# A cross-attention block: head outputs turned by way of memory, score maxima turned by VectorE

## The diff under test

The turn of the maxima moves from TensorE and ScalarE to VectorE, which turns blocks of 32x32; a unit's split maxima are stored by one DMA and loaded by six in place of two. A unit's raw outputs, with each denominator repeated over eight rows, go to memory by one store; once a batch eight loads bring numerators and denominators back with features on partitions, VectorE takes the reciprocals and GpSimd multiplies. The projection moves from the first unit of a batch to its third, and its weights are loaded in the same order of rows. The four parts of the K split move from one in each unit to two in the second and two in the third. In the feed-forward layer the last batch's outputs come in after the second batch.

```diff
-    MX_STEP, O_STEP, OT_STEP, Y_STEP = 3, 4, 8, 11
+    INV_STEP, Y_STEP = 3, 9
...
-        mx_neg = sb("mx_neg", [P, 2, HG * QT], fp32)
-        mx_t = sb("mx_t", [HG * QT, 2, P], fp32)
-        mx_bf = sb("mx_bf", [HG * QT, 2, PARTS, P], bf16)
+        mx_neg = sb("mx_neg", [P, 2, 32], fp32)
+        mx_t = sb("mx_t", [P, 2, 32], fp32)
+        mx_bf = sb("mx_bf", [P, 2, PARTS, 32], bf16)
...
+        od = sb("od", [P, 2, S], fp32)
+        o_num, o_den = od[:, 0, :], od[:, 1, :]
+        w_o2 = work[:, w0:w0 + D]
...
-        mx_scr = nc.dram_tensor("mx_scr", [2, HG * QT, PARTS, P], bf16, kind="Internal").ap()
+        mx_scr = nc.dram_tensor("mx_scr", [2, P, PARTS, 32], bf16, kind="Internal").ap()
+        mx_rows = mx_scr.rearrange("b (a j) n i -> b n j a i", a=P // 32)
...
+        o_scr = nc.dram_tensor("o_scr", [2, G, P, S], fp32, kind="Internal").ap()
...
                 sp.dma_start(mx_scr[par], mx_bf[:, par, :, :]).then_inc(mx_stored, 16)
                 sp.wait_ge(mx_stored, 16 * (u + 1))
                 for hb in range(2):
-                    sp.dma_start(q2_op[half(hb, 0, PARTS), slot, :, :].rearrange("a r (t q) -> a (r t) q", t=QT),
-                                 mx_scr[par, PR * QT * hb:PR * QT * (hb + 1), :, :].rearrange("j a q -> a j q")).then_inc(mx_loaded, 16)
+                    for n_ in range(PARTS):
+                        sp.dma_start(q2_op[half(hb, n_, n_ + 1), slot, :, :].rearrange("o r (t a i) -> o (r t) a i", t=QT, i=32),
+                                     mx_rows[par, n_, PR * QT * hb:PR * QT * (hb + 1), :, :].unsqueeze(0)).then_inc(mx_loaded, 16)
...
+            def store_o(u):
+                sp.wait_ge(o_done, u + 1 + 4)
+                if u % G == 0 and u >= 2 * G:
+                    sp.wait_ge(od_loaded, 16 * HD * (u // G - 1))
+                sp.dma_start(o_scr[u // G % 2, u % G], o_raw[:, u % 2, :]).then_inc(o_stored[u % 2], 16)
+            def load_o(n_):
+                for p in range(2):
+                    sp.wait_ge(o_stored[p], 16 * G // 2 * n_)
+                sp.wait_ge(oT_ready, n_)
+                heads = o_scr[(n_ - 1) % 2].rearrange("g (h n r) s -> (g h) n r s", h=HG, n=4)
+                for d in range(HD):
+                    sp.dma_start(od[NH * d:NH * (d + 1), :, :], heads[:, 0:2, d, :]).then_inc(od_loaded, 16)
...
-                    sp.wait_ge(o_done, G * i + g + 1)
+                    store_o(u - 1)
                     if g == 0:
                         sp.wait_ge(k_stored, 48 * (i + 1))
                     load_unit(i, g)
+                elif u:
+                    store_o(u - 1)
                 if u + 1 < G * B:
                     load_max(u + 1)
+                if u > G and u % G == 1:
+                    load_o(u // G)
...
+            store_o(G * B - 1)
+            load_o(B)
...
+                link(nc.gpsimd.memset(v_op[:, lo:hi, :, :, HD:2 * HD], 1.0))
...
+            def normalise(n_):
+                pool.wait_ge(o_inv_ready, n_)
+                pool.wait_ge(y_ps, n_)
+                nc.gpsimd.tensor_tensor(oT, o_num, o_den, ALU.mult).then_inc(oT_ready, 1)
...
-                if g == 1:
+                if g == 3:
...
-                normalise(u, (g - 1) % G)
...
+                if g == 2 and i:
+                    normalise(i)
+                if g == 3:
...
-                if i + 2 < B:
-                    split_k(i + 2, g)
+                if i + 2 < B and g in (1, 2):
+                    split_k(i + 2, 2 * g - 2)
+                    split_k(i + 2, 2 * g - 1)
...
-                    if t == O_STEP + LOOK:
-                        take_turned(i, g, ring_bank(("o", g)))
-                    if g == 0 and t == OT_STEP + LOOK:
-                        take_oT(i, ring_bank(("b",)))
-                    if g == 1 and t == Y_STEP + LOOK - KT:
+                    if g == 2 and t == Y_STEP + LOOK:
                         take_y(i, ring_bank(("y",)))
-                    if t == MX_STEP + LOOK and not (last and g == G - 1):
-                        take_max(G * i + g + 1, ring_bank(("m", g)))
...
+            def turn_max(u):
+                dve.wait_ge(mx_ready, u + 1)
+                if u > 1:
+                    dve.wait_ge(mx_split, 4 * (u - 1))
+                nc.vector.transpose(mx_t[:, u % 2, :], mx_neg[:, u % 2, :]).then_inc(mx_ev, 1)
...
+                if c == 0 and pos:
+                    turn_max(G * i + g - 1)
...
+            def invert(n_):
+                dve.wait_ge(od_loaded, 16 * HD * n_)
+                nc.vector.reciprocal(o_den, o_den).then_inc(o_inv_ready, 1)
+            def normalise_last():
+                dve.wait_ge(o_inv_ready, B)
+                dve.wait_ge(y_ps, B)
+                nc.vector.tensor_tensor(oT, o_num, o_den, ALU.mult).then_inc(oT_ready, 1)
...
+                    if g == 2 and t == INV_STEP and i:
+                        invert(i)
...
-            normalise(B * G, G - 1, PV_BANK)
-            take_oT(B, PV_BANK)
-            take_x(2)
-            take_y(B, PV_BANK)
-            norm_last()
-            finish(0)
-            scale_last()
-            for i in range(0, B // 2 - 2):
-                for k in (1, 2):
-                    b = 2 * i + k
-                    take_x(b + 2, k % 2)
-                    finish(b, k % 2, i + k // 2)
+            for b in range(B - 3):
+                take_x(b + 2)
+                finish(b)
+                if b == 1:
+                    invert(B)
+                    normalise_last()
+                if b == 2:
+                    take_y(B, PV_BANK)
+                    norm_last()
+                if b == 3:
+                    scale_last()
...
-                    if t == MX_STEP and not final:
-                        ring_free(("m", g), i)
-                        turn_max(G * i + g + 1, (g + 1) % 2, ring_bank(("m", g)))
-                    if t == O_STEP:
-                        ring_free(("o", g), i)
-                        turn_o(G * i + g, (g - 1) % 2, ring_bank(("o", g)))
-                    if g == 0 and t == OT_STEP:
-                        ring_free(("b",), i)
-                        turn_back(i, ring_bank(("b",)))
-                    if g == 0 and t == Y_STEP:
+                    if g == 2 and t == Y_STEP:
...
-                turn_o(B * G, 1, PV_BANK)
                 widen(1)
-                turn_back(B, PV_BANK)
-                turn_x(2)
-                narrow(0)
-                project_o(B, PV_BANK)
-                widen(2)
-                for b in range(1, B - 3):
+                for b in range(0, B - 3):
                     turn_x(b + 2)
                     narrow(b)
+                    if b == 2:
+                        project_o(B, PV_BANK)
```

More of the change, by code:

```diff
@@ L96, in flamingo_block @@
             ORDER += [("s", g_, t_ + 2, 0), ("s", g_, t_ + 2, 1)]
[L97 to L103, removed]
+            if g_ == 2 and t_ == Y_STEP:
                 ORDER.append(("y",))
@@ L168, in flamingo_block @@
         half_neg = sb("half_neg", [P, B * QT], fp32)
-        one_neg = sb("one_neg", [P, QT, HG], fp32)
         ln_sum = sb("ln_sum", [P, B * QT], fp32)
@@ L219, in flamingo_block @@
         w0 = 0
-        oT = work[:, w0:w0 + S]
+        od = sb("od", [P, 2, S], fp32)
+        o_num, o_den = od[:, 0, :], od[:, 1, :]
+        w_o2 = work[:, w0:w0 + D]
         w0 = w0 + S
@@ L234, in flamingo_block @@
         o_raw = work[:, o_rest:o_rest + 2 * S].rearrange("p (b s) -> p b s", b=2)
-        o_q = work[:, o_rest + 2 * S:o_rest + 2 * S + QT * D].rearrange("p (t d) -> p t d", t=QT)
+        oT = work[:, o_rest + 2 * S:o_rest + 3 * S]
         blT_pj = sb("blT_pj", [RANK, D], fp32)
-        o_inv = sb("o_inv", [P, QT, HG], fp32)
         inv_s = sb("inv_s", [P, 4], fp32)
@@ L325, in flamingo_block @@
         mx_split = sem("mx_split")
-        mxT_ps = sem("mxT_ps")
         mx_ev = sem("mx_ev")
@@ L333, in flamingo_block @@
         o_done = sem("o_done")
-        o_turned = sem("o_turned")
-        o_norm = sem("o_norm")
-        oT_ps = sem("oT_ps")
+        o_stored = [sem(f"o_stored{p}") for p in range(2)]
+        od_loaded = sem("od_loaded")
+        wo2_loaded = sem("wo2_loaded")
+        o_inv_ready = sem("o_inv_ready")
         oT_ready = sem("oT_ready")
@@ L346, in flamingo_block @@
         work_set = sem("work_set")
-        o_ev = sem("o_ev")
         y_ev = sem("y_ev")
@@ L517, in load_max @@
                 if u > 1:
-                    sp.wait_ge(mx_loaded, 32 * (u - 1))
+                    sp.wait_ge(mx_loaded, 96 * (u - 1))
                 sp.wait_ge(mx_split, 4 * (u + 1))
@@ L534, in load_ffn, with load_wo @@
                 sp.dma_start(a_pj, io["L0_ffn_A_proj"]).then_inc(weights_loaded, 16)
+            def store_o(u):
[10 more added lines that the diff above has]
+                    sp.dma_start(od[NH * d:NH * (d + 1), :, :], heads[:, 0:2, d, :]).then_inc(od_loaded, 16)
+            def load_wo():
+                for d in range(HD):
```

(67 more changed lines are left out.)

## What the kernel has to compute

```python
def reference(x, ctx_1024, mask_SxS2_fk0, g_xattn, g_ffn, ...):
    # inside the attention, per head (q from layernorm(x), k and v from ctx_1024):
    scores = jnp.einsum('bhqd,bhkd->bhqk', q, k) / math.sqrt(HEAD_DIM)
    scores = scores + attn_mask[None, None, :, :]
    attn = jax.nn.softmax(scores, axis=-1)
    ctx = jnp.einsum('bhqk,bhkd->bhqd', attn, v)
    return ctx @ Wo + bo
    ...
    x = x + jnp.tanh(g_xattn[0]) * _L0_xattn_ref(_layernorm(x, axis=-1), ctx_1024, ctx_1024, mask_SxS2_fk0, ...)
    x = x + jnp.tanh(g_ffn[0]) * _L0_ffn_ref(_layernorm(x, axis=-1), ...)
    return x
```

## Where the time went without the edit

| what | value |
|---|---|
| time, median of 3 runs | 659.16 us (658.68 to 660.21) |
| profiled execution, its own time | 661.62 us |
| its span | 659.3 us |
| TensorE busy (matmuls) | 622.4 us, 94% |
| VectorE busy | 549.2 us, 83% |
| ScalarE busy | 547.4 us, 83% |
| GpSimd busy | 278.1 us, 42% |
| DMA moved | 77.52 MB, mean 118 GB/s |

### Its profile

How to read it: one execution, slowest core, us unless ns; L and a number is a source line. 1 busy time by engine, 2 the same in 40 slices (tenths; PEclk the granted TensorE clock), 3 DMA queues, 4 the chain that set the end, 5 groups by cost and what they waited for, 6 DMA issues and landing times.

```text
span 659.3 us, 17025 instructions
## 1 busy us (share of the span) xinstructions
PE 622.4 (94%) x6822; PEld 268.3 (41%) x6822; DVE 549.2 (83%) x652; ACT 547.4 (83%) x1092; POOL 278.1 (42%) x490
## 2 busy tenths in 40 slices
PE   6979989999999999999999999999999999999998
PEld 4746543333333333333333333333333333333487
DVE  7966768999999999999999999999999999964041
ACT  5746658999999999999999999999999999996553
POOL 3045325564275428443834383438342722260100
PEclk9989989999999999999999999999999999998899
DMA  8999982454624262426342624262425242000001
GB/s 302 312 333 354 319 324 53 104 143 94 174 57 108 59 173 57 106 58 172 61 108 55 166 55 114 53 176 51 104 52 127 52 102 51 3 3 1 1 25 42
DMA packets 47354, 77.52 MB, mean 118 GB/s; under 512 B 9871, under 2 KB 32439, under 8 KB 47274
## 3 DMA queue, kind: packets, MB, share of 16 engines
q1 hardware_dynamic: 45140, 71.27, 40.7%
q10 hardware_dynamic: 2134, 5.14, 2.5%
HBM read 49.54 MB, written 26.53 MB: 115 GB/s over the span
## 4 chain that ended last, share of the span: by engine, by line
PE 58%; DVE 18%; ACT 8%; SPq 7%; issue 5%; DMA 4%; POOLq 0%; DVEq 0%; POOL 0%; ACTq 0%
PE ps L1364 24%; DVE mx_part L1041 16%; PE ps L1346 13%; PE ps L1298 12%; ACT pt L898 7%; PE ps L1404 2%; PE ps L1417 2%; SPq L438 2%; DMA k_scr<-mask_q 1%; PE ps L1323 1%; SPq L458 1%; DMA q_ops<-q_scr 1%; DMA q_scr<-q_first 1%; DVE mx_neg L1048 1%; PE ps L1386 1%
## 5 line engine op out<-in xcount | busy, mean ns | idle before, releaser
L1041 DVE TENSOR_REDUCE mx_part<-ps 128x2 f32<-128x800 f32 (+1 forms) x512 | 482.3, 988 | 44.8 <-PE ps L1298 34.4
L898 ACT ACTIVATE pt<-ps 128x512 f32<-128x512 f32 (+1 forms) x832 | 451.9, 596 | 54.1 <-PE ps L1346 40.8
L1364 PE MATMUL ps<-pt,v_op 128*32 128x256 f32 (+1 forms) x3328 | 269.7, 396 | 7.8 <-issue 7.8
L1298 PE MATMUL ps<-k_op,q_ops 54*128 54x400 bf16 (+1 forms) x1024 | 174.3, 337 | 0.4 <-DMA q_ops<-q_scr 0.4
L1346 PE MATMUL ps<-q_ops,k_op 54*128 54x256 bf16 (+1 forms) x1664 | 164.5, 276 | 6.1 <-ACT pt L898 1.8
L1364 PEld LDWEIGHTS ps<-pt,v_op 128*32 128x32 f32 (+1 forms) x3328 | 66.8, 108 | 102.3 <-ACT pt L898 52.4
L1346 PEld LDWEIGHTS ps<-q_ops,k_op 54*128 54x128 bf16 (+1 forms) x1664 | 57.1, 96 | 103.5 <-ACT pt L898 82.2
L1298 PEld LDWEIGHTS ps<-k_op,q_ops 54*128 54x128 bf16 x1024 | 49.5, 93 | 121.2 <-issue 59.7
L641 POOL CAST mx_bf<-mx_t 8x128 bf16<-8x128 f32 x32 | 9.0, 282 | 185.4 <-ACT mx_t L864 174.2
L663 POOL TENSOR_TENSOR o_inv<-work,one_neg 128x8 f32<-128x8 f32 x32 | 52.8, 1649 | 21.3 <-ACT work L879 18.7
L610 POOL CAST k_pool<-k_pool 128x1601 bf16<-128x1601 f32 x7 | 10.7, 1523 | 55.0 <-DMA k_pool<-k_scr 47.5
(11 more groups left out here) (165 smaller groups left out, 442.9 us busy)
## 6 DMA issues: line engine op xcount, KB each, us to landing
k_scr<-k_pool SPq DMA_DIRECT2D x24, 400.2 KB, 5.5
k_op<-k_scr SPq DMA_DIRECT2D x64, 150.1 KB
k_op<-k_scr SPq DMA_DIRECT2D x64, 100.1 KB
v_scr<-v_op SPq DMA_DIRECT2D x8, 768.0 KB
q_ops<-q_scr SPq DMA_DIRECT2D x128, 48.0 KB
v_in<-v_scr SPq DMA_DIRECT2D x8, 768.0 KB
k_pool<-k_scr SPq DMA_DIRECT2D x7, 800.5 KB, 7.6
work<-in_ctx ACTq DMA_DIRECT2D x6, 768.0 KB
```

Of the source, the lines that this page charges most:

```text
L898: act.activation(pt[0:r, slot, hb * BANK:(hb + 1) * BANK], bank(step_bank(g, t, hb))[0:r, :], ACT.Exp).then_inc(exp_done, 1)
L1041: nc.vector.tensor_reduce(mx_part[:, g % 2, :, pr, qt, n], ps[:, 2 * (c % 2):2 * (c % 2) + 2, 0:hi - lo], AX.X, ALU.max).then_inc(s1_done, 1)
L1298: m = nc.tensor.matmul(outs[hb], q1_op[half(hb, 0, KR), slot, pr, qt * P:(qt + 1) * P], kv_k[half(hb, 0, KR), slot, pr, lo:hi], start=(arm ...
L1364: m = nc.tensor.matmul(bank(PV_BANK)[32 * h:32 * h + 32, 0:S], v_op[0:r, g, t, h, :], pt[0:r, (KT * g + t) % 4, (h % 2) * BANK + (h // 2) ...
```

## Forecast, written ahead of the run

TensorE, VectorE and ScalarE ran nearly full, coupled by the scores ring; VectorE was to become the limit. Units 0.4 us shorter over some 30 (12 us) plus 1 to 2 us in the tail took 659 to 646 us, range 637 to 656.

## On the chip

Slower: a run takes 10.4% more time than it did.

The changed kernel takes 726.96 us in the median (725.95 to 729.62), the kernel before 658.92 us beside it: a ratio of 1.1043, interval 1.0998 to 1.1088. 646 us were forecast; the change made it 68 us slower. Ratios leave out the few repeats of a kernel that were slower at a lower clock, and compare with the kernel before run beside, so a ratio need not be the quotient of two medians given here.

The account below looks back on a forecast made before the run.

Parts of the forecast that it names:

- VectorE would become the limit: In the steady units, VectorE's 15.0 us of work become about 15.25; with idle time kept, a unit takes 15.6 us.
- 0.35 of VectorE's 1.0 us of idle time a unit would be kept: In the steady units, 0.35 us of VectorE's 1.0 us idle time stays, added to its 15.25 us of work.
- the maxima are not held up: On GpSimd, half empty: the K split in pairs does not delay the maxima; no time was charged for it.
- The way to the other side: Maxima land after the next unit's first scores need them: TensorE stands 0.5 us in 32 units, about 672 us; slower 0.09.
- What VectorE takes on: Turn of the maxima and a reciprocal once in four units, priced by a copy: at most 0.53 us a unit, likelier 0.25.
- 12 us from the turns taken out: Turns and copies leave TensorE and ScalarE; units become 0.4 us shorter, over some 30 units 12 us.
- The tail: End of the kernel: loses the outputs' turns and a 1.44 us stall, waits once for store and loads; 1 to 2 us gained.

## Review

### Why the prediction was wrong

The change is 10.4% slower (726.96 us against 658.92), because a unit's maxima are now loaded by six DMAs and not by two. SyncE issues the six in 3.8 us, the two in 0.56 us, and it does so at the end of an order that TensorE waits for: outputs copied, outputs stored, ten loads of a later unit, maxima stored, the store awaited, maxima loaded, next unit's first scores. From the start of the store to the end of the last load's issue it takes 6.4 us in the mean, and 3.0 us with the maxima's part undone. TensorE stands 45.2 us behind these loads, up to 5.2 us at a time. After such a gap its clock is at 1.2 GHz for a while, by estimate from the mean granted clock in all 119 us against 21 us before, and it is also busy 21 us longer (643.6 against 622.4) with fewer matmuls. With the maxima's part alone undone the kernel took 656.02 us; with twelve spare loads of rows that nothing reads (3.8 us of issue) then put ahead of the two real ones it took 744.96 us, and with the same twelve behind them 687.98 us.

- **That VectorE would become the limit, with a unit of 15.6 us.** This is the step that failed, by what it left out: it took TensorE, ScalarE and VectorE for the only candidates, and put SyncE's order at nothing. That 0.35 of VectorE's 1.0 us of idle time a unit would be kept had no row behind it; its idle time ahead of the reductions rose from 44.8 to 109.6 us, 3.4 us a unit. The mechanism is real where the maxima come on time: with four stores and two loads in place of one and six, a stretch of 70 us had VectorE busy for 68.2 us, 0.4 us of idle time a unit, and units of 15.6 us; that kernel still stalls elsewhere and took 660.74 us.
- **That the maxima are not held up.** The prediction looked at GpSimd alone, and GpSimd was indeed ready: it stood waiting for the turned maxima in 31 of 32 units (362.6 us). What was not summed is the trip behind it, one store and the loads in SyncE's order. A row of the kernel before had its price: a load of maxima took 0.27 us to issue. That a load of sixteen short runs takes 0.59 us no row showed, but six for two was to be read from the diff.
- **The way to the other side.** It was named (maxima landing after the first scores need them), with a chance of 9% for slower, at 0.5 us a unit and 672 us (659 and 32 times 0.5 are 675). The mechanism was right and the size was not: 45.2 us of standing, 1.4 us a unit, and the half clock behind it, for which it had no term. The Trainium skill, "TensorE: Matmul & The Clock Gate", section "HAM oscillation — how this bites in real kernels", tells of a kernel whose clock falls again and again because TensorE waits for DMAs. This trace agrees: granted clock 0.52 in the 7.4 us after a gap of 5.2 us, and eight matmuls in 1.08 us against 0.64.
- **What VectorE takes on: 0.25 us a unit, 0.53 at most.** Mis-sized: the turn takes 0.20 us, the reciprocal 1.74 us a batch, so 0.20 + 1.74 / 4 = 0.64 us. The copy of equal size, 0.42 us, was no upper bound for a reciprocal.
- **12 us from the turns taken out, 0.4 us a unit.** With the maxima's part undone, the rest of the change gave 4 us (656.02 us, ratio 0.9932, 0.9903 to 0.9961), and the units had no share in it: four took 64.6 us there and 64.5 us before. Three were shorter (15.5 to 15.7 us in place of 15.8), but the unit with the reciprocal and the projection took 17.7 us, where the longest took 17.0 before. That the reciprocal's 1.74 us make it longer is likely, and was not tried; nor was the K split alone.
- **The tail, 1 to 2 us shorter.** This held: from the last scores matmul to the end it was 38.1 us (621.2 to 659.3) and is 36.4 us (689.7 to 726.1).

A first account of the loss, that the maxima's trip starts when they are known and is longer than the time left to it, fell too. With the maxima known about 1 and 3 us earlier the kernel took 719.66 and 728.31 us: in the second SyncE waited for maxima in 3 units in place of 23, but TensorE stood as long, since SyncE had the outputs and the unit's loads to issue first. With the maxima moved ahead of those it took 739.39 us, and GpSimd waited 76.1 us for the values' load, which now stood behind them.

### What to carry to other kernels

Count the issue time of DMAs as work of the queue that issues them, and put it in the sum when that queue's order feeds the next stage; a layout that takes about 0.25 us a unit off TensorE and as much off ScalarE cost 71 us by 3.2 us more of issue a unit (726.96 us with it, 656.02 without). When a stall comes from a queue, starting its input earlier is of no use until the queue is free to take it. And price a stall of TensorE with the time at half clock behind it, not by the gap alone.

### What was not expected of the hardware

The time to issue a DMA did not follow its bytes. A load of 3 KB in twelve runs of 256 bytes took 0.27 us, one of 1 KB in sixteen runs of 64 bytes 0.59 us, a store of 24 runs of 64 bytes 0.65 us, and the store of 24 KB in 128 runs of 192 bytes 0.34 us. What sets the time was not tried. A reciprocal of 128x256 on VectorE took 1.74 us, four times the copy of the same size (0.42 us).
